# Masked copies of the row maxima: from VectorE and ScalarE to ScalarE alone, in the attention of a decoder layer

## The chip, the cores and the metric

One core of a Trainium2 chip. The metric is the device time of one execution in microseconds (us); a run's time is that of its slowest core, here the only one. Engines are called PE (TensorE), ACT (ScalarE), DVE (VectorE), POOL (GpSimd) and SP (SyncE, which issues the DMAs).

## The reference

Three blocks, each followed by a residual and a layer norm, on x of 2 x 256 tokens of width 512: a state-space block (128 heads of 64), a cross-attention on a context of 2 x 512 tokens (32 query heads of 16, 8 key/value heads, so four query heads share one), and a mixture of three experts. The change lies in the cross-attention:

```python
q = (query @ Wq).reshape(b, sq, 32, 16)
k = jnp.repeat((key @ Wk).reshape(b, sk, 8, 16), 4)   # and v alike
probs = softmax(q @ k.T * 16 ** -0.5)
out = (probs @ v) @ Wo
```

## The kernel before

`attention_ffn_block` holds a program for each engine, ordered by semaphores written out by hand. The attention runs in eight **passes**, one for each key/value head kv (0 to 7), each with the four query heads that share it. Queries and keys are split into three bf16 parts, stacked as 96 rows of `q_st` and `k_st`, so that one product of bf16 numbers gives nearly an fp32 one. There are three buffers of each (`RING`), reused in turn.

The softmax takes its maximum in advance. For each pass there are eight **steps** n, and two kinds of score products. The *row products* (`row_scores`, L1495) give scores with queries on the partitions, in `max_ps`; DVE reduces them to negated row maxima (`row_max`, L1329). POOL splits the 16 columns of maxima in three bf16 parts (`split_max`), PE turns them (`max_rows`, L1505) into 12 rows of `odd_ps` (three parts of four heads), and four *masked copies* (`max_row`), one for each query head, put them under that head's queries in `q_st` (rows 96 to 107), each with all rows but its own three multiplied by zero. Then the *score products* (`scores`, L1516), with keys on the partitions, over all 108 rows, give scores less their maximum in `sc_ps`; ACT takes the exponential (`exps`, L1270), and PE multiplies by the values (`values`, L1530) into `pv_ps`. At the end of a pass ACT copies `pv_ps` to `pv` (L1287), PE turns it into `odd_ps` (`turn_pv`, L1541), and DVE normalises (L1341, L1343).

PE's order in a pass is, for n = 0 to 7: values n; scores n + 2 of this pass, or 0 and 1 of the next one; the row products of step 7 of pass kv + 1 (at n = 0) or of step n - 1 of pass kv + 2 (n = 1 to 7); at n = 2 the turned maxima of pass kv + 1. Then `turn_pv`. So the row maxima run seven steps ahead (`AHEAD = 7`).

The masked copies for pass kv + 1 are shared before: ACT does heads 0 and 1 behind exponentials 4 and 5 (its own `max_row`, L1265), DVE does heads 2 and 3 behind its row maxima of n = 5 (its `max_row`, L1335). DVE's copies first wait for ACT's two. `scores` of step 0 wait for all four:

```python
if n == 0:
    pe.wait_ge(m_row_done, REP * kv + REP)
pe.wait_ge(probs_done, 8 * kv + n - 1 + 2)
```

For pass 0 the copies are done ahead of the loop, by ACT (L1276) and by DVE after its first row maximum of pass 1 (L1362 to L1367). Pass 6 still copies for pass 7 but has no row products left; pass 7 has neither (the last two `head` calls of each engine).

SP refills the buffers for passes 3 to 7 (L1201 to L1204): when the last scores of a pass are made (`sc_ready`), it issues six DMAs of keys and six of queries for three passes on, and `row_scores` waits for all of them (`st_in`) at its step 0, that is at n = 1 of the next pass:

```python
for kv in range(RING, KVH):
    sp.wait_ge(sc_ready, 8 * (kv - RING + 1))
    load_keys(sp, early, kv)
    load_queries(kv)
```

Of the kernel before, what the change touches and what calls it, by code (L numbers as in the profile page):

```python
# [5 lines left out]
ALU = mybir.AluOpType  # L6
# [23 lines left out]
REP = AH // KVH  # L30
# [5 lines left out]
RING = 3  # L36
# [21 lines left out]
ROWS = len(TERMS) * AD  # L58
MROWS = 3 * REP
# [1015 lines left out]
def attention_ffn_block(nc, A, x_acc, early):  # L1075
# [4 lines left out]
    with ExitStack() as ctx:  # L1080
        def sb(name, shape, dt=F32):
            return ctx.enter_context(nc.sbuf_tensor(name, shape, dt))
# [8 lines left out]
        odd_ps = ctx.enter_context(nc.psum_tensor("odd_ps", [P, 512], F32))  # L1091
# [3 lines left out]
        ident, ident_b, head_mask = early.ident, early.ident_b, early.head_mask  # L1095
# [17 lines left out]
        q_st = [sb(f"q_st{i}", [P, REP, T], BF16) for i in range(RING)]  # L1113
# [4 lines left out]
        rest = probs[:].rearrange("p a (b t) -> p (a b) t", b=2)  # L1118
# [49 lines left out]
        AHEAD = 7  # L1168

        @block.sync  # L1170
        def _(sp):
# [5 lines left out]
            def load_queries(kv):  # L1177
                s = kv % RING
                for i, (qj, _) in enumerate(TERMS):
                    sp.dma_start(q_st[s][AD * i:AD * (i + 1)],  # L1180
                                 q_parts_d[qj, kv * REP * AD:(kv + 1) * REP * AD].rearrange("(h d) t -> d h t", h=REP)
                                 ).then_inc(st_in[s], 16)
# [67 lines left out]
        @block.scalar  # L1250
        def _(act):
            act.wait_ge(halves_set, 1)
            for k in range(1, KD, 2):
                act.wait_ge(xT_ready, k + 1)
                nc.scalar.copy(x1T[:, k, :], banks[4 + k]).then_inc(xT_odd, 1)
            for j in range(KD):
                act.wait_ge(q_ready, j + 1)
                nc.scalar.mul(q_parts[:, 0, j, :], banks[j], SCALE).then_inc(part1_done, 1)
                act.wait_ge(rest_done, j + 1)
                nc.scalar.copy(q_parts[:, 1, j, :], rest[:, j, :]).then_inc(part2_done, 1)  # L1260

            def max_row(kv, s, h):
                act.wait_ge(mT_ready, kv + 1)
                rows = slice(ROWS, ROWS + MROWS)
                nc.scalar.activation(q_st[s][rows, h, :], odd_ps[rows, :], ACT.Copy, scale=head_mask[rows, h:h + 1]  # L1265
                                     ).then_inc(m_row_done, 1)

            def exps(kv, n):
                act.wait_ge(sc_ready, 8 * kv + n + 1)
                nc.scalar.activation(probs[:, n % 2, :], sc_ps[n % 2][:].rearrange("p a k -> p (a k)"), ACT.Exp  # L1270
                                     ).then_inc(probs_done, 1)

            nc.scalar.activation(lead[:, 4:5], minus_half[:, 0:1], ACT.Exp).then_inc(probs_done, 2)
            nc.scalar.copy(lead[:, 5:6], minus_half[:, 0:1]).then_inc(pv_done, 1)
            act.wait_ge(early.loaded, 6 * 16)
            for h in range(2):  # L1276
                max_row(0, 0, h)

            def head(kv, s, more=True):
                for n in range(2, 8):  # L1280
                    exps(kv, n)
                    if n in (4, 5) and more:
                        max_row(kv + 1, (s + 1) % RING, n - 4)
                if more:
                    exps(kv + 1, 0)
                act.wait_ge(pv_ready, kv + 1)
                nc.scalar.copy(pv[:], pv_ps[:]).then_inc(pv_done, 1)  # L1287
                if more:
                    exps(kv + 1, 1)

            exps(0, 0)
            exps(0, 1)
            with act.Fori(0, 2) as i:
                for s in range(RING):
                    head(RING * i + s, s)
            head(KVH - 2, 0)
            head(KVH - 1, 1, False)
            for k in range(1, KD, 2):
                act.wait_ge(x2T_ready, k + 1)
                nc.scalar.copy(x2T[:, k, :], banks[k]).then_inc(x2T_odd, 1)  # L1300
            act.wait_ge(soft_in, 1)
            nc.scalar.activation(pe_[:], lg[:], ACT.Exp).then_inc(soft_out, 1)
            act.wait_ge(small_in, 9 * 16)
            for e, func in enumerate((ACT.Tanh, ACT.Gelu, ACT.Silu)):
                for f in range(KD):
                    act.wait_ge(pre_ready, KD * e + f + 1)
                    nc.scalar.activation(actT[e % 2][:, f, :], banks[f], func, bias=b1[:, e, f:f + 1]
                                         ).then_inc(act_done, 1)

        @block.vector  # L1310
        def _(dve):
# [13 lines left out]
            def row_max(kv, s, n):  # L1325
                t, m = n // 2, n % 2
                for i in range(2):
                    dve.wait_ge(smax_ready, 16 * kv + 2 * n + i + 1)
                    nc.vector.tensor_reduce(nmax[:, s, t, 2 * m + i:2 * m + i + 1], max_ps[:, i, :], AX.X, ALU.max,  # L1329
                                            negate=True).then_inc(smax_done, 1)  # L1330

            def max_row(kv, s, h):
                dve.wait_ge(m_row_done, REP * kv + 2)
                rows = slice(ROWS, ROWS + MROWS)
                nc.vector.tensor_scalar(q_st[s][rows, h, :], odd_ps[rows, :], head_mask[rows, h:h + 1], None, ALU.mult  # L1335
                                        ).then_inc(m_row_done, 1)

            def normalise(kv):
                dve.wait_ge(pvT_ready, kv + 1)
                out = odd_ps[:].rearrange("p (t h d) -> p t h d", t=TT, h=REP)  # L1340
                nc.vector.reciprocal(rden[:], out[:, :, :, AD]).then_inc(rden_done, 1)  # L1341
                dve.wait_ge(rden_done, kv + 1)
                nc.vector.tensor_tensor(  # L1343
                    attn[:, :, bass.ds(kv * REP * AD, REP * AD)].rearrange("p t (h d) -> p t h d", h=REP),
                    out[:, :, :, 0:AD], rden[:].unsqueeze(3).to_broadcast([P, TT, REP, AD]),
                    ALU.mult).then_inc(attn_done, 1)


            def head(kv, s, rest, ahead):
                for n in range(8):  # L1350
                    if rest and n < 8 - AHEAD:
                        row_max(kv + 1, (s + 1) % RING, n + AHEAD)
                    if ahead and n >= 8 - AHEAD:
                        row_max(kv + 2, (s + 2) % RING, n - 8 + AHEAD)
                    if rest and n == 5:
                        max_row(kv + 1, (s + 1) % RING, 2)
                        max_row(kv + 1, (s + 1) % RING, 3)
                normalise(kv)

            for n in range(8):  # L1360
                row_max(0, 0, n)
            row_max(1, 1, 0)  # L1362
            dve.wait_ge(early.loaded, 6 * 16)
            for h in (2, 3):
                max_row(0, 0, h)
            for n in range(1, AHEAD):
                row_max(1, 1, n)  # L1367
            with dve.Fori(0, 2) as i:
                for s in range(RING):
                    head(RING * i + s, s, True, True)  # L1370
            head(KVH - 2, 0, True, False)
            head(KVH - 1, 1, False, False)
            for k in range(KD):
                dve.wait_ge(aT_ready, k + 1)
# [57 lines left out]
            for i, best in enumerate((v1, v2)):  # L1432
                s = sel[:, :, i, :]
# [302 lines left out]
```

## Time and profile before

| | us |
|---|---|
| median of 3 runs | 1082.65 (1080.8 to 1084.34) |
| the profiled execution, its time | 1081.38 |
| its span in the trace | 1079.6 |
| attention: first row products to the last turn | about 810 to 959 of the span |

The profile is of one execution. A timeline row has the start in us, the duration (of several instructions together where it ends in xN), the engine, the line of the kernel and the operation, what is written from what, and in brackets how long the engine stood idle ahead of it and what released it. PE is the matmul; its ends are modelled. In a table of stretches each engine has its busy time and count, then the granted clock of PE as a share of full speed, the share of the DMA engines and GB/s.

### The profile page before, as it was taken

What the parts mean: (1) busy time and instruction counts of PE and PEld (TensorE: products, weight loads), DVE (VectorE), ACT (ScalarE), POOL (GpSimd) and SP (SyncE); (2) the same over time, 40 slices, a digit from 0 to 9 for tenths busy, and PEclk for the clock granted to TensorE, in tenths of its full rate; (3) what the DMA queues carried; (4) which work ended last, traced back from release to release, by engine and by line L of the source; (5) the groups of instructions that cost most, each with busy time, mean ns of one, the idle gap of its engine ahead of it and who ended that gap; (6) DMA issues with size and microseconds to landing.
All of it is one profiled execution on the core that took longest, in us unless ns stands there. A gap on an engine that the chain in (4) does not pass through costs nothing. (4 is left out here: it accounts for less than half of the span.)

```text
span 1079.6 us, 18809 instructions
## 1 busy us (share of the span) xinstructions
PE 1000.9 (93%) x5746; PEld 707.6 (66%) x5746; DVE 832.0 (77%) x1352; ACT 618.4 (57%) x1060; POOL 416.6 (39%) x332
## 2 busy tenths in 40 slices
PE   5589999999999999999999999999987988989997
PEld 4467877878787787787878778787751222234443
DVE  6898988979989897998999799887647677633424
ACT  4587667586675757757576765765321656640210
POOL 1046546545554663564555455456600000000001
PEclk9799999999999999999999999999995889998999
DMA  5645534434444454354354344461027211000001
GB/s 180 206 145 162 165 112 143 158 121 156 147 137 136 137 164 136 126 156 146 116 175 144 115 159 137 135 244 42 9 82 291 115 44 34 10 1 1 0 1 39
DMA packets 46319, 127.62 MB, mean 118 GB/s; under 512 B 7504, under 2 KB 13136, under 8 KB 45648
## 3 DMA queue, kind: packets, MB, share of 16 engines
q1 hardware_dynamic: 46288, 127.23, 35.7%
q8 instruction: 17, 0.28, 0.1%
q14 instruction: 14, 0.11, 0.0%
HBM read 123.40 MB, written 3.80 MB: 118 GB/s over the span
## 5 line engine op out<-in xcount | busy, mean ns | idle before, releaser
L884 PE MATMUL proj_ps<-h_hi,w_hi 128*128 128x512 f32 x568 | 228.8, 403 | 0.2 <-DVE w_lo L644 0.2
L654 DVE SCALAR_TENSOR_TENSOR conv_acc<-proj_ps,conv_w,conv_acc 128x510 f32<-128x510 f32 (+2 forms) x237 | 176.8, 746 | 60.2 <-ACT conv_acc L429 37.2
L884 PE MATMUL proj_ps<-h_hi,w_lo 128*128 128x512 f32 x568 | 221.7, 390 | 0.0
L884 PE MATMUL proj_ps<-h_lo,w_hi 128*128 128x512 f32 x568 | 221.1, 389 | 0.0
L354 POOL TENSOR_TENSOR y_tmp<-y_tmp,gate 128x512 f32<-128x512 f32 x64 | 130.1, 2033 | 224.5 <-DVE y_tmp L693 224.5
L429 ACT ACTIVATE conv_acc<-proj_ps,conv_b,conv_w 128x512 f32<-128x512 f32 x79 | 61.2, 775 | 160.2 <-PE proj_ps L884 159.9
L644 DVE TENSOR_TENSOR w_lo<-w_raw,w_hi 128x512 fp32r<-128x512 f32 x144 | 137.6, 977 | 13.0 <-ACT w_hi L421 12.9
L884 PEld LDWEIGHTS proj_ps<-h_hi,w_lo 128*128 128x128 f32 x568 | 106.6, 188 | 23.4
L884 PEld LDWEIGHTS proj_ps<-h_hi,w_hi 128*128 128x128 f32 x568 | 106.8, 188 | 21.6 <-issue 1.2
L884 PEld LDWEIGHTS proj_ps<-h_lo,w_hi 128*128 128x128 f32 x568 | 107.0, 188 | 19.8
L347 POOL TENSOR_TENSOR off_mat<-off_mat,cb_off 128x512 f32<-128x512 f32 x64 | 82.7, 1293 | 60.5 <-DVE cb_off L720 60.5
L1329 DVE TENSOR_REDUCE nmax<-max_ps 128x1 f32<-128x512 f32 x128 | 82.5, 686 | 30.3 <-PE max_ps L1495 29.1
L366 POOL TENSOR_TENSOR sq_sum<-sq_sum,sq 128x512 f32<-128x512 f32 x56 | 79.2, 1415 | 64.0 <-ACT sq L474 64.0
L965 PE MATMUL out_ps<-wo_hi,y_hi 128*128 128x512 f32 x256 | 99.9, 390 | 0.0
L965 PE MATMUL out_ps<-wo_lo,y_hi 128*128 128x512 f32 x256 | 99.6, 389 | 0.0
L965 PE MATMUL out_ps<-wo_hi,y_lo 128*128 128x512 f32 x256 | 99.5, 389 | 0.0
L359 POOL TENSOR_TENSOR y_lo<-y_tmp,y_hi 128x512 fp32r<-128x512 f32 x64 | 86.6, 1353 | 22.3 <-ACT y_hi L469 22.3
L1270 ACT ACTIVATE probs<-sc_ps 128x1024 f32<-128x1024 f32 x64 | 65.3, 1023 | 50.3 <-PE sc_ps L1516 49.6
L699 DVE SCALAR_TENSOR_TENSOR wo_lo<-wo_raw,gnorm,wo_hi 128x512 fp32r<-128x512 f32 x64 | 86.4, 1351 | 5.1 <-ACT wo_hi L462 5.1
L949 PE MATMUL y_ps<-m_mat,hc 128*64 128x128 f32 x1024 | 81.9, 281 | 8.2 <-DVE hcd L676 5.0
L421 ACT CAST w_hi<-w_raw 128x512 fp32r<-128x512 f32 x144 | 87.4, 608 | 1.1 <-PE proj_ps L884 1.1
L685 DVE TENSOR_TENSOR m_mat<-m_mat,cb 128x1024 f32<-128x1024 f32 x64 | 77.8, 1216 | 3.8 <-ACT m_mat L487 3.5
(250 smaller groups left out, 1638.7 us busy)
## 6 DMA issues: line engine op xcount, KB each, us to landing
w_raw<-in_w_main SPq DMA_DIRECT2D x72, 512.0 KB, 3.3
m_mat<-acs_rows SPq DMA_DIRECT2D x64, 512.0 KB, 5.3
wo_raw<-in_w_out SPq DMA_DIRECT2D x32, 512.0 KB, 3.3
off_mat<-exp_acs SPq DMA_DIRECT2D x64, 256.0 KB, 4.3
w<-in_w SPq DMA_DIRECT2D x2, 3072.0 KB, 17.2
q_st<-q_parts_d SPq DMA_DIRECT2D x48, 64.0 KB, 2.2
early_space<-in_ctxT SPq DMA_DIRECT2D x1, 2048.0 KB, 9.0
k_st<-k_parts_d SPq DMA_DIRECT2D x48, 32.0 KB, 1.8
```

The costliest lines, as they stand in the source:

```text
L347: nc.gpsimd.tensor_tensor(off_mat[:, u % 2], off_mat[:, u % 2], cb_off[:].unsqueeze(1).to_broadcast([P, 2, NB, P]), ALU.mult).then_inc(off ...
L354: nc.gpsimd.tensor_tensor(y_tmp[:, u % 2, :], y_tmp[:, u % 2, :], gate[:, u % 2, :], ALU.mult).then_inc(gated, 1)
L359: nc.gpsimd.tensor_tensor(y_lo[:, u % 2, :], y_tmp[:, u % 2, :], y_hi[:, u % 2, :].bitcast(F32), ALU.subtract).then_inc(y_lo_done, 1)
L366: nc.gpsimd.tensor_tensor(sq_sum[:], sq_sum[:], sq[:], ALU.add).then_inc(sq_done, 1)
L421: nc.scalar.copy(w_hi[:, n % WR].rearrange("p k o -> p (k o)"), w_raw[:, j % WR, n % 2].rearrange("p k o -> p (k o)")).then_inc(w_hi_done, 1)
L644: nc.vector.tensor_tensor(w_lo[:, n % WR].rearrange("p k o -> p (k o)"), w_raw[:, n // 2 % WR, n % 2].rearrange("p k o -> p (k o)"), w_hi[ ...
L654: ins = nc.vector.scalar_tensor_tensor(acc[:, :, k:], src[:, :, :SEQ - k], conv_w[:, col, KC - 1 - k], acc[:, :, k:], ALU.mult, ALU.add)
L699: nc.vector.scalar_tensor_tensor(wo_lo[:, u % 2, :], wo_raw[:, u // 2 % 2, u % 2, :], gnorm[:, bass.ds(g * U + u, 1)], wo_hi[:, u % 2, :]. ...
L884: ins = nc.tensor.matmul(ps[:], w[:, n % WR, k, :], h[:, k, :], start=k == 0 and i == 0, stop=k == KD - 1 and i == 2)
L949: nc.tensor.matmul(y_ps[rows, cols], hc[:, u % 2, c, rows], m_mat[:, 2 * u + hh, cols], start=True, stop=c % 2 == 0)
L965: ins = nc.tensor.matmul(out_ps[t][:], y[:, u % 2, t * P:(t + 1) * P], w[:, u % 2, :], start=u == 0 and i == 0, stop=u == U - 1 and i == 2)
L1329: nc.vector.tensor_reduce(nmax[:, s, t, 2 * m + i:2 * m + i + 1], max_ps[:, i, :], AX.X, ALU.max, negate=True).then_inc(smax_done, 1)
```

## The change

All four masked copies of a pass are done by ACT: those of heads 0 and 1 behind exponentials 4 and 5 as before, those of heads 2 and 3 both behind exponential 6. DVE's `max_row` and its calls go, with its wait for ACT's copies. Ahead of the loop ACT does all four of pass 0, and DVE runs its row maxima of pass 1 without a break.

```diff
             act.wait_ge(early.loaded, 6 * 16)
-            for h in range(2):
+            for h in range(REP):
                 max_row(0, 0, h)
...
                     exps(kv, n)
                     if n in (4, 5) and more:
                         max_row(kv + 1, (s + 1) % RING, n - 4)
+                    if n == 6 and more:
+                        for h in (2, 3):
+                            max_row(kv + 1, (s + 1) % RING, h)
                 if more:
                     exps(kv + 1, 0)
...
-            def max_row(kv, s, h):
-                dve.wait_ge(m_row_done, REP * kv + 2)
-                rows = slice(ROWS, ROWS + MROWS)
-                nc.vector.tensor_scalar(q_st[s][rows, h, :], odd_ps[rows, :], head_mask[rows, h:h + 1], None, ALU.mult
-                                        ).then_inc(m_row_done, 1)
-
...
-                    if rest and n == 5:
-                        max_row(kv + 1, (s + 1) % RING, 2)
-                        max_row(kv + 1, (s + 1) % RING, 3)
                 normalise(kv)
 
             for n in range(8):
                 row_max(0, 0, n)
-            row_max(1, 1, 0)
-            dve.wait_ge(early.loaded, 6 * 16)
-            for h in (2, 3):
-                max_row(0, 0, h)
-            for n in range(1, AHEAD):
+            for n in range(AHEAD):
                 row_max(1, 1, n)
```

## Rows read from the trace of the kernel before

**Rows 1.** Stretches: pass 3 into 4, pass 5 into 6, five passes
```profile
896.91:912.21 15.30, 13.16 (x108) 4.32 (x105) 12.34 (x21) 10.05 (x12) 1.47 (x6) 1.00 0.15 39
...
928.98:937.25 8.27, 6.13 (x37) 2.02 (x33) 5.22 (x9) 4.00 (x5) 0.00 (x0) 0.79 0.00 0
...
846.61:928.98 82.37, 71.67 (x525) 23.87 (x521) 61.81 (x101) 50.58 (x56) 7.37 (x30) 0.92 0.13 36
```

**Rows 2.** Waits in the heads: us in total, times, longest
```profile
PE sc_ps L1516 <- DVE q_st L1335: 12.8, 6, 2.1
```

**Rows 3.** Timeline of pass 1 from its step 1 into step 6
```profile
857.43 0.61 PE L1495 MATMUL max_ps<-k_st,q_st 96*128 96x512 bf16 x2
...
862.70 1.02 ACT L1270 ACTIVATE probs<-sc_ps 128x1024 f32<-128x1024 f32 x1
...
863.37 0.61 PE L1516 MATMUL sc_ps<-q_st,k_st 108*128 108x512 bf16 x2
...
864.01 2.63 SPq L107 DMA_DIRECT2D k_st<-k_parts_d  x6
864.01 1.02 ACT L1270 ACTIVATE probs<-sc_ps 128x1024 f32<-128x1024 f32 x1 [0.29 <-PE sc_ps L1516]
...
864.34 0.64 PE L1530 MATMUL pv_ps<-probs,v_kv 128*32 128x256 f32 x8
865.55 1.43 DVE L1335 TENSOR_SCALAR q_st<-odd_ps,head_mask 12x512 bf16<-12x512 f32 x2
866.68 2.77 SPq L1180 DMA_DIRECT2D q_st<-q_parts_d  x6
...
867.12 0.60 PE L1516 MATMUL sc_ps<-q_st,k_st 108*128 108x512 bf16 x2 [2.14 <-DVE q_st L1335]
```

**Rows 4.** Short stretches with the granted clock, PE alone
```profile
868.00:868.50 0.50, 0.50 (x9) 0.84 0.46 131
...
871.50:872.00 0.50, 0.50 (x9) 0.75 0.00 0
...
841.00:841.50 0.50, 0.50 (x9) 0.97 0.91 393
...
819.00:820.00 1.00, 0.81 (x3) 0.50 0.39 126
```

**Rows 5.** Copies by line: duration in ns min/median/max, first and last start
```profile
L1265 ACT ACTIVATE q_st<-odd_ps,head_mask x16: 664/679/680, 824.1 to 943.9; 12x512 bf16<-12x512 f32 x16
...
L1335 DVE TENSOR_SCALAR q_st<-odd_ps,head_mask x16: 749/754/760, 825.4 to 945.3; 12x512 bf16<-12x512 f32 x16
```

**Rows 6.** Timeline, row products of step 7 of pass 3, then steps 0, 1
```profile
902.64 0.61 PE L1495 MATMUL max_ps<-k_st,q_st 96*128 96x512 bf16 x2
...
904.74 0.60 PE L1495 MATMUL max_ps<-k_st,q_st 96*128 96x512 bf16 x2
...
906.27 0.61 PE L1495 MATMUL max_ps<-k_st,q_st 96*128 96x512 bf16 x2
```

**Rows 7.** Timeline: the last issue of a refill, and the view of q_st
```profile
869.01 0.43 SPq L1180 DMA_DIRECT2D q_st<-q_parts_d  x1
...
DMA to landing us min/median/max: 2.1/2.2/2.4
```

**Rows 8.** Timeline of the start, copies of pass 0
```profile
823.89 1.04 PE L1495 MATMUL max_ps<-k_st,q_st 96*128 96x512 bf16 x2
...
824.06 1.25 ACT L1265 ACTIVATE q_st<-odd_ps,head_mask 12x512 bf16<-12x512 f32 x2 [12.91 <-PE odd_ps L1505]
...
826.88 4.08 DVE L1329 TENSOR_REDUCE nmax<-max_ps 128x1 f32<-128x512 f32 x6
...
830.02 1.91 PE L1516 MATMUL sc_ps<-q_st,k_st 108*128 108x512 bf16 x4
```

**Rows 9.** Timeline of pass 6, exponentials 6 and 7
```profile
944.61 1.94 ACT L1270 ACTIVATE probs<-sc_ps 128x1024 f32<-128x1024 f32 x2
...
946.26 0.60 PE L1516 MATMUL sc_ps<-q_st,k_st 108*128 108x512 bf16 x2
```

## The prediction

> **What bounds the kernel now.** I read the page first, then the stretches by window, the waits, and the timeline of one pass. TensorE (PE) is the busiest engine over the whole span, but the edit touches only the attention heads, some 120 us at the end of the layer before the experts. There the second view [rows 1] gives the time from the last score product of one pass to that of the next: 82.37 us for five passes, of which one took 15.30 us at a granted clock of 1.00, so the other four took (82.37 - 15.30) / 4 = 16.77 us each. The view of the waits [rows 2] names what holds PE: six waits of up to 2.1 us, 12.8 us in sum, for the copies that VectorE (DVE) writes into `q_st` in line 1335.
>
> The timeline of pass 1 [rows 3] shows why. DVE finishes the row maxima of step 5 and only then does its two copies, 865.55 to 866.98. PE was through with the values of step 6 at 864.98 and could have begun the first scores of the next pass; it begins at 867.12. ScalarE (ACT) has finished exponential 7 at 865.03 and stands idle. So the wait is a matter of order on DVE, not of load: DVE is busy for 12.34 of the 15.30 us.
>
> There is a second price behind the wait. The granted clock falls from 1.00 to 0.50 (of 2.4 GHz, so to 1.2 GHz) at 868.3, just after the idle stretch, and is back at 871.75 (a stretch of 0.5 us with a mean of 0.84 changed after 0.34 us) [rows 4]. The pass in which it did not fall is the one of 15.30 us [rows 1]; the fall costs 16.77 - 15.30 = 1.47 us. All five others (passes 0, 1, 2, 4, 5) have it.
>
> **The change, part by part.** I count from the start of the last score product of pass kv, 863.37 in [rows 3], called zero.
>
> *Copies 2 and 3, in the loop.* ACT ends exponential 6 at +0.35. A copy of ACT takes 679 ns by itself, DVE's 754 ns [rows 5]; two of ACT in a row take 1.25 us [rows 8]. So the copies run from +0.37 to +1.62, and exponential 7 from +1.64 to +2.66 instead of from +0.64. They add no wait of their own: they read what copies 0 and 1 have read before them, so exponential 7 and what follows it are all that is queued behind them. ACT then has 10.05 [rows 1] + 1.25 = 11.3 us of work in a pass, and DVE 12.34 - 1.43 = 10.9 us. Both are hidden if a pass stays above 13 us.
>
> *PE after that.* Without a wait the scores of the next pass would start at +1.61; with ACT's copies done they start at +1.68 instead of +3.75 (867.12): 2.07 us earlier. The row products follow 0.44 us behind, at +2.13; DVE has finished the maxima that they overwrite by then (its copies started right behind them, at 865.55, +2.18, and the first of the two is done 0.65 us earlier). The values of step 7 need exponential 7 (+2.66), so +2.73, nearly when PE is free. Scores at +3.30, row products at +3.75. ACT does the first exponential of the next pass until +3.70 and the copy of pv until +4.30; the turn of pv can start at +4.37, where PE is free at +4.3. By the pass that kept its clock, row products of step 7 and of the next step 0 are 2.10 us apart [rows 6]; with 0.07 for that wait, step 0's come at +5.92 and step 1's, one step of 1.53 later, at +7.45.
>
> *What is late next: the queries of the pass after.* The row products of step 1 are the first to read the slot that SyncE refills. SyncE starts at +0.64, when the last scores are done [rows 3, 7], and this moment doesn't move. Twelve issues later its last one starts at 869.01, +5.64, and lands 2.2 us later (2.1 to 2.4) [rows 7], so +7.9. Before, PE came there 16.77 - 5.94 = 10.8 us after zero (the 5.94 is worked out in the next sentence but one), and the transfer was hidden by 3 us; now PE waits 0.4 to 0.5 us, so step 1's row products start at +7.93. From them to the last score product is 863.37 - 857.43 = 5.94 us [rows 3]. **A pass becomes 7.93 + 5.94 = 13.87 us**, and is then paced by the loads, not by ACT or DVE. The wait of 0.45 us is far below the 2.14 us after which the clock fell, so I take the clock as kept.
>
> *Passes 0 to 4*: 82.37 - 5 x 13.87 = 13.0 us saved. *Pass 5 into pass 6*: no load follows. From zero to the first values of pass 6 it took 8.27 us [rows 1], and now +4.93, so 3.3 us saved.
>
> *Pass 6* has no row products left and is bound by ACT: its exponentials 6 and 7 run back to back from 944.61 to 946.55, DVE's copies beside them, and PE's scores at 946.26 did not wait for DVE [rows 9]. Here two copies on ACT are not hidden: 1.25 us lost, less some 0.05 of overlap, 1.2 us.
>
> *The start.* Before, DVE waited for ACT's two copies and did its own, and began the row maxima of pass 1 from step 1 at 826.88. The products were there from 823.89; the first maximum could begin about 0.6 us later, 824.5. The scores at 830.02 follow the maxima, so they come at 827.6. ACT's four copies end at 824.06 + 2.5 = 826.6, before that [rows 8]. Saved: 2.4 us. PE works at half clock there until 841.0 [rows 4]. It got the clock back after a stretch in which it had no gap left; such a stretch now begins 2.4 us earlier, so I add 0.4 us (the bounds are 0 and 1.5, one more stretch like the one that costs 1.47).
>
> **The sum**: 2.4 + 0.4 + 13.0 + 3.3 - 1.2 = 17.9 us. The profiled execution took 1081.38 us (span 1079.6), which gives 1063.5. The median of the runs shown is 1082.65, 1.3 us above it, which would give 1064.8. I take 1064.
>
> **Bounds of what the trace doesn't show.** Copies of ACT between exponentials 6 and 7: 1.25 to 1.43 us, the latter two single ones or DVE's pair; 1.25, as the same pair stands in [rows 8]; the rest would move a pass by nothing, the loads pace it. The landing: 2.1 to 2.4 us, 2.2 taken, +-0.2 x 5 = 1 us. The wait for the loads as a whole: between none (passes of 13.4, 2.2 us better) and 1 us each (3 us worse). The clock behind the heads: PE has gaps there too, and moved by 18 us they may meet another clock; one or two falls of 1.47 us either way.
>
> **A rule against the change.** By [rows 5] ACT's copy, 679 ns, is a tenth shorter than DVE's. The Trainium skill, "ScalarE: Activation LUTs", section "Rules for kernel authors", tells to give a plain multiply to VectorE and not to ScalarE. The same page ("What ACT_TABLE_LOAD costs") prices an activation with a pointer operand at 280 ns + 0.833 ns an element, estimated 0.71 us for 512, with 0.09 us of overlap back to back: the trace agrees. By the rule the copies belong on DVE, and the move is a loss of the kind of rival B; with the page's estimate the pair takes 1.33 us for 1.25 and the sum loses 0.1 us in pass 6. By the rows the shorter form is ACT's, and what counts is which engine is free.
>
> **The rivals.**
> *A: the clock still falls.* PE would keep some gaps in each pass: 0.1 us at step 6, 0.07 at the turn, 0.45 at the loads, more in pass 6. If these are enough, each of passes 0 to 5 keeps its 1.47 us, though hidden in part by the loads: a gain of 17.9 - 6 x 1.47 = 9 us, so 1073; with half of them, 1068. For: the clock stood at 0.50 with PE 0.81 busy at 819 to 820 [rows 4]. Against: pass 3 kept the clock even with the full 2.14 us. A page names such a mechanism: the Trainium skill, "TensorE: Matmul & The Clock Gate", section "A second HAM failure mode", has small idle times between groups of matmuls making the clock swing; no run here shows it yet.
> *B: ACT becomes the bound.* The delay of exponential 7 by 1 us passes on to the values, the copy of pv and the turn; if each hand-over costs 0.3 us more than I have it, passes take 14.8 instead of 13.87, 6 x 0.9 = 5.5 us less gain: 1069.5. Against: 11.3 us of work in 13.87.
> *C: the loads don't hold* (landing seen sooner): 1062.
> *D, slower: the clock stays low in the heads.* The start stays at half clock with PE busy for only 0.81 of the time. If the new pattern did that for the heads too, a pass would take 13.87 x 3.41 / (3.41 - 1.47) = 24.4 us, 10.5 more; beyond two such passes the gain of 18 us is used up, and with six the kernel takes 1127. Against: at half clock PE is the slowest engine in a pass, it then has no gaps, and the clock came back each time within 3.4 us.
> *E: nothing happens*: another wait of the same length stands behind DVE's. None does in the timeline; the loads give only 0.45 us.
>
> **From this to the numbers.** My forecast 0.70 (with C, which lies in its range, 0.78), A 0.12, B 0.06, D 0.02, E 0.02. The range takes the forecast with its bounds (1060 to 1067) and the half of A and B: 1060 to 1070. A measurement can tell some 0.3%, 3.2 us, from no change. Faster by more: 0.96; within: 0.02; slower: 0.02.
>
> **What would show it.** Right: no waits of PE for `q_st` above 0.3 us in passes 0 to 5, the clock at 1.00 from some 838 to the end of the heads, passes of 13.9 us, a new gap of 0.4 to 0.5 us ahead of the row products of step 1 in passes 1 to 5, pass 6 longer by 1.2 us. Wrong: a clock of 0.50 inside a pass (A, D), PE waiting for exponential 7 or for pv (B), or passes of 13.4 us (C).

## The result and the profile after

The changed kernel takes 1066.1 us (median of 4 runs, 1064.43 to 1067.88), the kernel before 1083.39 us beside it: ratio 0.9844, 95% interval 0.982 to 0.9869. Run again in the last series of experiments (`e11_after`) it took 1066.82 us, ratio 0.988 (0.9851 to 0.9909). By the medians the change is worth 17.3 us here and 15.0 us there, and it is 13.5 us between the two profiled executions. The forecast was 1064 us, 18 us less.

The profiled execution was the slowest of its four: 1067.88 us, span 1066.1. First its stretches, as in [rows 1] (busy us and count of PE, PEld, DVE, ACT, POOL, then the granted clock, DMA share, GB/s): five passes, pass 0 into 1, pass 1 into 2, all of pass 6, and two short ones at the start and the end of a fall of the clock.

```profile
844.94:915.39 70.45, 66.97 (x524) 21.61 (x521) 54.50 (x91) 55.37 (x66) 7.37 (x30) 1.00 0.15 42
844.94:859.82 14.88, 13.38 (x109) 4.32 (x105) 10.90 (x19) 11.07 (x14) 1.47 (x6) 1.00 0.15 41
859.82:873.71 13.89, 13.38 (x109) 4.32 (x105) 10.90 (x19) 11.07 (x14) 1.48 (x6) 1.00 0.15 44
920.24:933.52 13.28, 11.22 (x92) 3.30 (x91) 2.46 (x5) 11.07 (x14) 1.07 (x5) 0.92 0.01 2
931.00:931.50 0.50, 0.49 (x8) 0.16 (x8) 0.00 (x0) 0.50 (x1) 0.00 (x0) 0.90 0.00 0
934.50:935.00 0.50, 0.50 (x6) 0.13 (x2) 0.00 (x0) 0.00 (x0) 0.00 (x0) 0.69 0.00 0
```

Five passes take 70.45 us where they took 82.37, all at a clock of 1.00. Pass 6 takes 13.28; the same stretch took 11.79 before. There the clock stands at half from 931.4 to 934.8.

The timeline of pass 1 answers to [rows 3]; the moment that the prediction calls zero, the start of the last score product of the pass, is 859.82 here:

```profile
859.82 0.60 PE L1506 MATMUL sc_ps<-q_st,k_st 108*128 108x512 bf16 x2
860.17 1.25 ACT L1265 ACTIVATE q_st<-odd_ps,head_mask 12x512 bf16<-12x512 f32 x2
...
860.46 2.63 SPq L107 DMA_DIRECT2D k_st<-k_parts_d  x6
...
861.56 0.60 PE L1506 MATMUL sc_ps<-q_st,k_st 108*128 108x512 bf16 x2
...
864.11 0.63 PE L1531 MATMUL odd_ps<-ident,pv 128*128 128x128 f32 x4
...
867.76 0.60 PE L1485 MATMUL max_ps<-k_st,q_st 96*128 96x512 bf16 x2 [0.38 <-DMA q_st<-q_parts_d]
```

The copies start at +0.35 and end at +1.60, the next scores start at +1.74 (forecast +1.68), the turn of pv at +4.29 (+4.37), and the row products that read the refilled slot at +7.94 (+7.93), after a wait for the load. The view of the waits of the heads names no DVE copy any more:

```profile
PE max_ps L1485 <- DMA q_st<-q_parts_d: 2.7, 5, 1.4
```

Five waits, 2.7 us in sum, the longest, in pass 1, 1.4 us:

```profile
853.87 0.60 PE L1485 MATMUL max_ps<-k_st,q_st 96*128 96x512 bf16 x2 [1.37 <-DMA q_st<-q_parts_d]
```

**The account of the two profiled executions**, after less before, in us (minus is time saved):

| stretch | forecast | measured |
|---|---|---|
| all ahead of the first row products (810.25, 811.18) | 0 | +0.9 |
| from there to the first scores (830.02, 828.43) | -2.4 | -2.5 |
| to the last score product of pass 0 | -0.4 | -0.1 |
| passes 0 to 4 | -13.0 | -11.9 |
| pass 5 into 6 | -3.3 | -3.4 |
| pass 6 | +1.2 | +1.5 |
| pass 7 and all behind it | 0 | +2.0 |
| sum | -17.9 | -13.5 |

The first line has nothing to do with the change: in the second profile of the changed kernel (`e11_after`) the first row products come at 810.00. The last line is the clock: PE is at half speed until 934.8, from 945.1 to 948.5 and from 982.6 to 989.4; before it was from 981.0 to 987.8 alone. Of its 2.0 us, 0.6 lie in pass 7, up to the last turn of pv, and 1.4 behind it. All the profiles bear this out. In the six in which the clock falls within 2 us behind the last turn, it is 122.6 to 122.8 us from there to the end of the span; in six without that fall 121.2 to 121.6 us. (In the remaining one, `e3_dve_step4`, the fall near 981 is half as long as well, and it takes 119.9.)

### The profile page after: what moved, and what is told of

It reads as the page before. It is cut to its first block and busy times, and to the rows that moved or that the text cites. A ratio compares the mean times of both kernels' runs of the same rounds, so it can differ in the third digit from the quotient of the medians.

```text
span 1066.1 us, 18802 instructions
## 1 busy us (share of the span) xinstructions
PE 997.4 (94%) x5746; PEld 706.8 (66%) x5746; DVE 820.7 (77%) x1336; ACT 626.5 (59%) x1076; POOL 416.6 (39%) x332
## 5 line engine op out<-in xcount | busy, mean ns | idle before, releaser
L480 ACT ACTIVATE m_mat<-m_mat,acs_tok 128x128 f32<-128x128 f32 x256 | 80.1, 389 | 1.6 <-DMA m_mat<-acs_rows 1.6
```

Of the source, the lines that this page charges most:

```text
L480: ins = nc.scalar.activation(m_mat[:, 2 * u, cols], m_mat[:, 2 * u, cols], ACT.Abs, scale=-1.0, bias=acs_tok[:, c, bass.ds(g * HG + 2 * u, ...
```

## The experiments

My theory: the price before was one of order (PE waits 2.14 us for DVE's copies) and of the clock (1.47 us behind each such wait); the changed passes are paced by the refills; in pass 6 two more copies on ACT are paid in full. The rivals were A (the clock falls all the same), B (ACT is the new bound) and C (the loads don't hold). Of an edit only the lines that matter are shown. Ratios and intervals are against the kernel before on the same chip; totals of different kernels in microseconds may stem from different chips, on which the kernel before took 1081.8 to 1083.4 us.

**The start alone** (`e1_start`), the kernel before with
```diff
-            for h in range(2):
+            for h in range(REP):
                 max_row(0, 0, h)
...
-            row_max(1, 1, 0)
             dve.wait_ge(early.loaded, 6 * 16)
-            for h in (2, 3):
-                max_row(0, 0, h)
-            for n in range(1, AHEAD):
+            for n in range(AHEAD):
```


> Only the part ahead of the loop is changed: ACT makes all four copies of pass 0, DVE runs on. My theory: the scores of pass 0 come 2.4 us earlier and nothing else moves: 1081 us against 1083.4 (-0.2%). Rival (the start is a wait for ACT, as four of its copies take 2.5 us): no change.

1079.52 against 1081.96 us, ratio 0.9976 (0.9964 to 0.9988): 2.6 us. From the first row products to the first scores it takes 811.16 to 828.61, 17.45 us for 19.77. As expected.

**The loop alone** (`e9_loop`): the changed kernel, the start as before (`max_row` of heads 2 and 3 of pass 0 on DVE again).

> The changed kernel with the start of the kernel before (pass 0: two copies by ACT, then two by DVE). My theory: the changed kernel less the 2.4 us of the start, which the run of the start alone gave: 2.4 us more than the changed kernel. Rival (start and loop overlap in what they gain, as both move the time at which the clock comes back): the same as the changed kernel.

1068.3 us, beside 1066.82 of the changed kernel on the same chip. The 1.5 us lie within the scatter of both (1066.16 to 1069.89 and 1065.39 to 1073.24), and in the profiled executions this kernel is even the shorter one (1064.4 against 1065.0 us of span), so the totals decide nothing here and the stretches have to. The two starts do differ by 2.3 us at the first scores (19.58 against 17.25 us behind the first row products), but from there to the first turn of pv the changed kernel needs 20.67 us and this one 19.58: the clock comes back near 837 in both, so 1.1 us of the earlier start is run at half clock. The rival is half right: start and clock overlap, in this pair of executions.

**The clock alone** (`e2_filler`), the kernel before, in `scores` for n = 0 of passes 1 to 6:
```diff
+                    pe.wait_ge(probs_done, 8 * kv + n - 1 + 2)
+                    for _ in range(8):
+                        nc.tensor.matmul(sc_ps[0][:, 0, :].rearrange("p (h t) -> p h t", h=2),
+                                         k_st[s][0:ROWS, b * CS + c * P:b * CS + (c + 1) * P],
+                                         q_st[s][0:ROWS, 0:2, b * SEQ:(b + 1) * SEQ], start=True, stop=True)
                     pe.wait_ge(m_row_done, REP * kv + REP)
```


> The kernel before, with eight more products of 512 columns ahead of the first scores of each of passes 1 to 6, into the PSUM bank that these scores overwrite; they fill 1.7 of PE's 2.14 us of waiting for DVE's copies. The wait stays. My theory of the clock: it no longer falls inside the passes, 5 x 1.47 = 7.3 us less, 1076 us. Rival (the fall costs nothing by itself, other waits hide it; or the clock follows something else than PE's idle time): 1083 us.

1072.91 us, ratio 0.9918 (0.9895 to 0.994): 9 us less, with more work and the wait for DVE left as it was. Its timeline, and its waits:

```profile
876.45 1.90 PE L1515 MATMUL sc_ps<-q_st,k_st 96*128 96x512 bf16 x8
877.09 1.43 DVE L1335 TENSOR_SCALAR q_st<-odd_ps,head_mask 12x512 bf16<-12x512 f32 x2
...
878.58 0.60 PE L1521 MATMUL sc_ps<-q_st,k_st 108*128 108x512 bf16 x2 [0.23 <-DVE q_st L1335]
```

```profile
PE sc_ps L1521 <- DVE q_st L1335: 1.4, 6, 0.2
```

```profile
865.86:881.23 15.37, 15.09 (x113) 5.02 (x113) 12.48 (x21) 10.21 (x12) 1.49 (x6) 1.00 0.14 40
```

DVE's copies end where they did, the scores start just behind them, and the pass takes 15.37 us at a clock of 1.00, the time of the one pass of before that had kept its clock [rows 1]. No clock falls in any pass. So some half of what the change brings was the clock. That it is 9 us and not 7.3 is only partly accounted for: five falls are 7.3, and the stretch to the first turn is shorter by 0.9 us more than by its fall, as the clock there comes back earlier.

**The order alone** (`e3_dve_step4`), the kernel before with DVE's copies one step earlier:
```diff
-                    if rest and n == 5:
+                    if rest and n == 4:
```


> The kernel before, DVE keeps its two copies but makes them one step earlier (behind its row maxima of step 4 instead of 5). My theory, that the price was one of order and not of the engine: PE's wait shrinks from 2.14 to about 0.6 us, the clock stays up, passes of some 14 us paced by the loads, pass 6 as before: 15 us less, 1068 us. Rival (DVE has too much to do in a pass of 14 us, its lag of 1.4 us goes on into the row products): passes of 15 us or more, 1074 us or more.

1067.42 us, ratio 0.9876 (0.9841 to 0.9911), with both engines still sharing the copies. The clock falls in none of its passes, PE waits for no load, and a pass is

```profile
864.04:878.37 14.33, 13.50 (x105) 4.31 (x105) 12.24 (x21) 10.05 (x12) 1.48 (x6) 1.00 0.14 42
```

Of 16.77 - 13.89 = 2.9 us that the change takes from a pass, 2.4 come by order alone, and in them the 1.47 us of the clock, which goes with the wait. Its total is not to be told from the changed kernel's; its runs fall in two pairs, near 1064.8 and 1070.2 us, and only one of the faster pair was profiled. The rival is right in one thing: at 14.33 us DVE's lag paces the pass and not the load (PE waits 0.58 us for its copies, and then 0.21 us for a row maximum that comes late).

**No refills** (`e5_no_refill`): the changed kernel without the loads of passes 3 to 7, which compute with the queries and keys of passes 0 to 2; what is left out is that data, not work of the engines.
```diff
-            for kv in range(RING, KVH):
-                sp.wait_ge(sc_ready, 8 * (kv - RING + 1))
-                load_keys(sp, early, kv)
-                load_queries(kv)
...
-                    pe.wait_ge(st_in[s], 16 * 2 * len(TERMS) * visit)
+                    pe.wait_ge(st_in[s], 16 * 2 * len(TERMS))
```


> The changed kernel without the refills of passes 3 to 7 and without PE's wait for them; those passes compute with the queries and keys of passes 0 to 2, so the refills are left out of the time. My theory: passes of 13.4 instead of 13.9 us, 2.5 to 3 us less than the changed kernel, 1063.5 us, and then DVE, PE and ACT in turn pace a pass. Rival (the wait for the loads only takes the place of another, of ACT or DVE): no change, 1066 us.

1063.28 us, ratio 0.9824 (0.9806 to 0.9842), runs within 0.8 us.

```profile
861.72:875.08 13.36, 13.20 (x105) 4.32 (x105) 10.90 (x19) 11.08 (x14) 1.48 (x6) 1.00 0.00 1
```

13.36 us (expected 13.4): the loads did pace the passes. ACT's 11.08 us of work are hidden, against rival B. (The output of this kernel is not that of the reference.)

**Pass 6 on DVE** (`e4_pass6_dve`): the changed kernel, in which `head(KVH - 2, ...)` makes copies 2 and 3 on DVE, as before.

> The changed kernel, but in pass 6 DVE makes copies 2 and 3 as before. My theory: pass 6 gets back the 1.25 us of two copies on ACT, and the idle times of PE that let the clock fall there (0.8 us more): 2 us less than the changed kernel, 1064 us. Rival (pass 6 is bound by something else): the same as the changed kernel, 1066 us.

1064.81 us, ratio 0.9837 (0.981 to 0.9865). Pass 6, turn to turn, is back at 11.77 us and pass 7 at 9.91, for 12.84 and 10.88 in the profile of the changed kernel: 2.0 us. (The totals differ by 1.3 to 2.0 us, with runs that overlap; the clean pair of totals is `e6_merged` and `e7_both`.) But in this execution the clock fell inside pass 2, behind a wait for a load:

```profile
868.09 0.60 PE L1494 MATMUL max_ps<-k_st,q_st 96*128 96x512 bf16 x2 [1.44 <-DMA q_st<-q_parts_d]
```

```profile
868.50:869.00 0.50, 0.50 (x9) 0.78 0.00 0
869.00:870.00 1.00, 1.00 (x10) 0.50 0.00 0
```

That pass took 16.50 us from turn to turn, the three behind it 13.9. This is rival A, seen once: a wait of 1.44 us was enough. But the length of the wait doesn't decide by itself. Waits for a load of 1.37 us (the changed kernel), 1.38 (`e10_filler6`) and 1.39 (`e9_loop`) were followed by no fall.

**Filler in pass 6** (`e10_filler6`): the changed kernel with three products as in `e2_filler`, ahead of the scores of pass 7.

> The changed kernel with three more products of 512 columns (0.65 us) in pass 6, in PE's wait for ACT's copies 2 and 3, into the bank that the scores behind them overwrite. My theory: pass 6 was 2.05 us longer, 1.2 of them by ACT and the rest by the fall of the clock there; with the filler the clock stays, and pass 6 and 7 are 0.8 us shorter. Rival (the falls behind pass 6 come anyway, a little later): no change of the total.

1065.14 us, ratio 0.9851 (0.9822 to 0.988). The clock stays up in pass 6 and at the end of the heads, and passes 6 and 7 take 12.72 and 9.91 us, 1.1 us less. A fall at 966 comes in its place. The total is 1.7 us below the changed kernel's, within its scatter: not settled. Nor is it shown that the filler kept the clock up. In `e9_loop`, which has no filler, PE stood idle in pass 6 just as long as in the changed kernel, the clock did not fall, and passes 6 and 7 took the same 12.72 and 9.91 us. The changed kernel, then `e9_loop`:

```profile
929.96 0.60 PE L1506 MATMUL sc_ps<-q_st,k_st 108*128 108x512 bf16 x2 [0.64 <-ACT q_st L1265]
```

```profile
930.43 0.60 PE L1513 MATMUL sc_ps<-q_st,k_st 108*128 108x512 bf16 x2 [0.64 <-ACT q_st L1265]
```

These two kernels do part the price of pass 6: against the 11.77 and 9.91 us of the profiles in which DVE makes these copies, the two copies on ACT cost 0.95 us while the clock stays up, and the fall of the clock costs 1.1 us more.

**Refills of two DMAs** (`e6_merged`): the changed kernel with rows stacked by dimension and then term, so that one DMA takes all 96; the parts are then written out to memory in that order too, with more DMAs.
```diff
-    for i, (_, kj) in enumerate(TERMS):
-        sp.dma_start(early.k_st[slot][AD * i:AD * (i + 1)], early.k_parts_d[kj, kv * AD:(kv + 1) * AD]
-                     ).then_inc(early.st_in[slot], 16)
+    sp.dma_start(early.k_st[slot][0:ROWS], early.k_parts_d[kv * AD:(kv + 1) * AD].rearrange("d i t -> (d i) t")
+                 ).then_inc(early.st_in[slot], 16)
```


> The changed kernel with another layout of the stacked parts in memory, rows ordered by dimension and then term, so that a refill is one DMA of keys and one of queries instead of six and six. The last issue comes at +1.1 us instead of +5.6, so PE doesn't wait for it: as without the refills in the passes, 2.5 to 3 us less than the changed kernel; ahead of pass 0 seven issues less or more stand against each other, 0 to 2 us less. 1063 us. Rival (the landing of a bigger DMA takes as much longer as the issues save): 1066 us.

1066.67 us, ratio 0.9856 (0.9838 to 0.9874): no gain, though the passes are 13.37 us. A load of queries now lands 3.6 to 3.8 us after its issue, for 2.2, and is still far ahead of its use (PE waits for no load). What was gained there, 3.5 us over five passes, was lost in large part ahead of pass 0, whose scores start 2.5 us later than in the profile of the changed kernel. The likely cause: the keys are written out with six DMAs instead of one at the end of the block before, and the next block starts only behind them.

```profile
790.79 3.09 SPq L330 DMA_DIRECT2D k_parts_d<-k_parts  x6
794.37 1.94 PE L1477 MATMUL sc_ps<-ident,x_acc 128*128 128x128 f32 x8 [4.54 <-PEq L115]
```

(These two rows are of `e7_both`, which has the same start; in the changed kernel PE begins at 792.79 after 1.84 us.)

**Both** (`e7_both`): `e4_pass6_dve` and `e6_merged` in one.

> The changed kernel with both: pass 6's copies 2 and 3 by DVE, and refills of one DMA each for keys and queries. My theory: the two gains add, 4 to 5 us less than the changed kernel, 1061.5 us. Rival (either gain is only the other's clock or wait): 1063.5 us.

1063.68 us, ratio 0.9832 (0.9814 to 0.9849): 3.0 less than `e6_merged` on the same chip, with runs that don't overlap. In the profiles passes 6 and 7 give 2.05 us of it, and 1.3 us come behind the last turn, where `e6_merged` has a fall of the clock and this kernel has none. My 4 to 5 us took for granted that merging gains by itself.

**The writes moved** (`e8_moved`): `e7_both` with the six writes of the keys issued by SP at the start of the attention block.

> As e7_both (pass 6's copies 2 and 3 by DVE, one DMA of keys and one of queries a refill), but the six DMAs that write out the stacked keys are issued at the start of the attention block instead of at the end of the block before, where they held up its end by some 3 us. My theory: the passes of 13.4 us stay, the attention starts as early as in the changed kernel, 3 us less than e7_both: 1060.5 us, the best of all. Rival (the writes are then late for the loads, and the first row products wait for them): 1063.5 us.

1059.04 us (1057.92 to 1060.25), ratio 0.9794 (0.977 to 0.9819), the fastest kernel here, and 22.7 us below the kernel before on its chip, where `e7_both` was 18.7 below: 4 us of gain for the 3 that I expected. PE waits 1.24 us at the start of the block instead of 4.54:

```profile
791.16 1.06 PE L1477 MATMUL sc_ps<-ident,x_acc 128*128 128x128 f32 x8 [1.24 <-PEq L115]
791.18 3.08 SPq L1172 DMA_DIRECT2D k_parts_d<-k_parts  x6
```

**The changed kernel again** (`e11_after`).

> The changed kernel itself again, beside the others on one chip. Both theories: 1065 to 1066 us against 1082; what I look for is whether the first one or two refills land late again and how the time scatters with it, by some 3 us, where the kernels with merged refills scatter by 1 us.

1066.82 us, 1065.39 to 1073.24. In its profile the first two loads are waited for 0.87 and 1.23 us, later ones 0.34 and 0.43; passes of 14.39 and 14.74 us, then 13.85 to 13.95. The same two long waits stand in `e9_loop` (1.22, 1.39), `e10_filler6` (0.94, 1.38) and `e4_pass6_dve` (1.28, 1.44). Kernels whose profile shows no wait for loads scatter by 0.7 us (`e6_merged`) and 1.1 us (`e7_both`), but also by 2.3 us (`e8_moved`) and by 5.8 us (`e3_dve_step4`, four runs). So it is open whether the scatter follows the late loads, and what made the run of 1073, as neither it nor the slower runs of `e3_dve_step4` were profiled.

## Why the prediction was right, and where it was off

The time, 1064 forecast and 1066.1 measured, lies in the range, and the sign and the two causes hold. That it came so near is in part luck: between the two profiled executions 13.5 us were saved for 17.9, with the first pass and the stretch behind the heads the worst misses, and the medians lie 3.8 us further apart than these two executions. Point by point:

- *The wait for DVE's copies and the clock behind it are what is removed*: shown, the clock by `e2_filler` (9 us without touching the wait), the order by `e3_dve_step4`.
- *Passes of 13.87 us, paced by the loads*: 13.89, 13.87, 13.84 and 13.97 us for passes 1 into 2 to 4 into 5, and 13.36 without loads. The term was mis-sized for the first pass, 14.88 us. The step that failed is the landing, "2.1 to 2.4 us, 2.2 taken": it was read from the loads of a kernel that never waited for them. A load of the first refill lands after up to 3.2 us; in this profile that is one issue that took 1.40 us for 0.43, in `e4_pass6_dve` and `e9_loop` every issue takes its 0.43 us and the landing is late all the same. In this profile PE waits 1.37 us for it, where the prediction had 1 us as its bound. That costs 1.1 us here; in other executions there are two such waits of 0.9 to 1.4 us. Why only the first two are late stays open; in `e3_dve_step4` they were not. The big transfer of the experts' weights is not in their way: it is over at 844.0 in this profile, and the first refill is issued from 845.58 on.
- *"The wait of 0.45 us is far below the 2.14 us after which the clock fell, so I take the clock as kept"*: true of 0.45 us, and the changed profile has no fall in passes 0 to 5. But the rows of before gave no lower bound for the wait that is enough, and 1.44 us was enough in `e4_pass6_dve`. By the Trainium skill, "TensorE: Matmul & The Clock Gate", section "Part 1: The HAM clock gate", the place at which the clock changes is not tied to the program's own time; the traces agree: the same wait of 2.14 us was followed by a fall in five passes and not in the sixth, and the same idle times in pass 6 by a fall in the changed kernel and by none in `e9_loop`.
- *Pass 6, 1.2 us lost*: 1.5, and 0.6 more in pass 7. The copies by themselves cost 0.95 us (`e9_loop`, `e10_filler6`), 0.25 less than forecast. The other 1.1 us are the clock: it fell there, with PE idle for 0.64 and 0.44 us, in both profiles of the changed kernel. I had put "more in pass 6" into rival A and nothing of it into the sum.
- *The start, 2.4 us*: 2.5 in the profile, 2.6 alone. *The clock's earlier return, 0.4 us*: 0.1 us in the two profiled executions, and the wrong way in the pair with and without the start, where 1.1 us of the 2.3 were given back.
- *Behind the heads, one or two falls either way*: 1.4 us for the worse in the profile behind the last turn, by a fall at 945 that the kernel before does not have; with the 0.6 of pass 7 that is the 2.0 of the table.
- *Rival B*: refuted by 13.36 us passes with 11.08 us of ACT. *C*: no, the loads hold. *D*: no, the clock stands at 1.00 from 839.3 to 931.4. *E*: no, the passes are shorter by what the wait and the clock took. *The rule against the change*: a multiply moved to ScalarE did not take longer. Two copies took 1.25 us and four at the start 2.40, for DVE's pair 1.43 [rows 3].

## What to carry to other kernels

Where one engine waits for another that is "not the bottleneck", look first at what the late work is queued behind: here one step earlier on the same engine gave nearly all of what moving it did. Count the clock of TensorE to a wait's price, and try it with filler products in the wait; see in the profile that the wait has stayed as it was. Once a wait is gone, work out when each load that was hidden by it lands, with a margin of its slowest landing; and look at what stands at the end of a block: here five more DMAs at the end of one made PE start the next some 2.7 us later.

## What the runs showed of the hardware that I had not expected

- PE's clock fell to half after an idle time of 1.44 us in an otherwise busy pass (`e4_pass6_dve`), and in a stretch of pass 6 with idle times of 0.64 and 0.44 us; it stayed there for some 3.4 us each time. The same idle times of pass 6 (`e9_loop`), and single ones of 1.37 to 1.39 us in three other profiles, were not followed by a fall: the time that PE stands idle doesn't tell by itself.
- A load of queries of 64 KB lands 2.2 us after its issue, but in the first or second refill up to 3.2 us; an issue on SP that takes 0.43 us took 1.40 us once and 1.48 us once (`e10_filler6`).
- One DMA of queries for 96 partitions lands after 3.6 to 3.8 us in `e6_merged` (up to 4.9 in the first refill of `e7_both`) where each sixth of it took 2.2. It is slower by itself, but it is issued 0.4 us behind the start of the refill, where the last of twelve issues came at 5.0 us.
